# Four-sample attention and dynamic convolution on one core: the norm chain of the next sample, its input chunks, the moments and the start of the first sample are rearranged

## The chip, the cores and the metric

One core of a Trainium2 chip runs the whole program. The metric is device time in microseconds (us) of the launch; lower is better. The engines are named as in the profile: PE is TensorE, PEld its weight loads, DVE is VectorE, ACT is ScalarE, POOL is GpSimd and SP is SyncE, which here only issues DMAs. All tensors are float32.

## What is computed

The input x has 4 samples of 96 channels and 128 x 128 pixels. Two blocks follow each other:

```python
x = x + window_attention(group_norm(x, 32 groups))      # 8x8 windows, shifted by 4, 6 heads of 16 channels,
                                                        # relative bias, mask at the image edges, projection
x = x + dynamic_depthwise_conv7x7(group_norm(x, 32 groups))
# group_norm: one mean and one variance for each sample and each group of 3 channels, over all pixels
# dynamic conv: pooled = mean of the normed sample; two small layers give 49 taps per channel and sample
```

So each sample needs a norm over all of its pixels before its attention can begin, and a second norm over all of the attention's output before its convolution can begin.

## The kernel before

**Tiling.** A sample is 8 rows of windows (`ROWS`). A row is 4 units (`KU`) of 8 windows, and a unit is 2 groups of 4 windows, so a sample has 64 groups. In the code `k` is the unit in the row, `h` the group in the unit, `i = 2k + h`, `b` the sample, `r` the row, `n` and `ua` run over all groups and units. The result of the attention stays in SBUF (`x1`); the convolution is done there by matmuls against banded matrices of the taps (`tb`), 24 steps `g` of 4 channels, and then transposed out (64 steps `m`).

**The steady loop.** For each group PE transposes the probabilities (L1057, `transpose`), makes the scores of the group three ahead (L1044, `scores`, `AHEAD = 3`), makes keys and the projection (`h == 0`; L1027, L1077, L1078) or values and queries (`h == 1`; L1033, L1023), and multiplies probabilities by values (L1070, `attend`). DVE adds bias to the scores (L802), takes their maximum (L807), their sum after the exponential (L811) and its reciprocal (L815), and adds the projection to x (L825). POOL subtracts the maximum (L388) and multiplies by the reciprocal (L393), and adds up x and its squares for the second norm (L402, L403, `sums`). ACT normalises input (L476), does the exponential (L510), copies PE's results out of PSUM and squares x (L531). Each engine's order is written out by hand; semaphores join them, and every engine works strictly in its order.

**The next sample's norm.** SP loads the next sample in 32 chunks of 512 pixels (`load_chunk`), two in flight, in rows 0 to 6, and DVE takes moments of each (L744, `row_chunk`). In row 7, all at `i == 0`, DVE combines them (`gn_aggregate`, L751 to L759), PE averages over groups (`gn_group`, L1012), DVE makes the variance (`gn_variance`, L762 to L766); ACT takes the root (`gn_sqrt`, L466) and DVE makes the scale at `i == 1` (`gn_finish`, L770 to L782). PE waits in front of that group's `attend` until the variance is read out, because `gn_group` wrote into the bank of `attend`.

**Between attention and convolution.** `head(b + 1)` runs the first four groups of the next sample while the second norm of this one is made: `moments` (on PE, matmuls of x's sums with a column of ones, L1175 to L1186), `moments_group`, `mean_row`, `hidden` (L1199); DVE makes the taps (`conv_setup`, up to the copy L936 into `ex`); SP stores `ex` to DRAM and SP and ACT load it back as bands (`load_taps`, L263). PE fills the wait with 14 products whose result is not used (`warm_up(WARM_CONV)`, L1084). ACT and DVE meanwhile fill the edges of x1 with means (L631, L634, L941). Groups 4 to 6 of the next sample go on, spread over the convolution.

**The start.** The first sample is loaded whole; its norm waits for 19 constants (`s_const`). It then runs the same `head(0, True)` as the other samples, ahead of row 0, which goes on at unit 2.

## Time and profile before

| what | value |
|---|---|
| three runs, median (lowest, highest) | 1667.57 us (1662.45, 1667.60) |
| the profiled execution's own time | 1666.26 us |
| its span, first to last instruction | 1664.4 us |
| PE, ACT, DVE, POOL busy | 91%, 72%, 68%, 61% of the span |
| mean granted TensorE clock | 0.956 |
| chain that ended last, by engine | PE 61%, POOL 10%, DVE 8%, issue 6%, ACT 5%, DMA 4% |

The span holds an opening of about 100 us, four attentions of some 290 us, four convolutions of some 65 us with the wait ahead of each, and the turns from one sample to the next. A time of the profile is a start in us from the beginning of the span. Matmuls of 512 columns count as two records each. A wait is shown in square brackets: the idle time before an instruction and what ended it.

### The profile page before, as it was taken

How to read it: one execution, taken by the hardware profiler on the slowest of the kernel's cores; microseconds unless marked ns; L12 is line 12 of the kernel's file. 1: busy time of each engine (PE TensorE's matmuls, PEld its weight loads, DVE VectorE, ACT ScalarE, POOL GpSimd, SP SyncE). 2: the span in 40 equal slices, each digit the busy share in tenths (PEclk: the TensorE clock that was granted, in tenths of full speed). 3: DMA queues.
4: the chain of work that ended last, by engine and by line, in shares of the span. 5: the costliest groups of instructions: out<-in, count | busy, mean ns of one | idle time of the engine just before them, and what ended most of it. 6: DMA issues, size and time to landing. Idle time of an engine off the chain costs nothing.

```text
span 1664.4 us, 55293 instructions
## 1 busy us (share of the span) xinstructions
PE 1519.8 (91%) x22846; PEld 1102.2 (66%) x22846; DVE 1139.6 (68%) x1881; ACT 1201.8 (72%) x2012; POOL 1016.1 (61%) x829
## 2 busy tenths in 40 slices
PE   0689999989989999989988999998999999999896
PEld 0367777756667777767566777776757777777655
DVE  4558888875557888875554788886565677777444
ACT  0568898876368888877445889896745888989424
POOL 1368888863118888867013888885610888888400
PEclk9989999998999999988896999997899999999898
DMA  9103322212662223311454223221155311111065
GB/s 229 34 11 89 87 63 67 63 41 58 135 186 61 68 68 87 87 45 33 85 132 137 62 69 95 77 63 45 33 110 168 95 40 39 39 46 45 21 138 174
DMA packets 95198, 134.24 MB, mean 81 GB/s; under 512 B 18808, under 2 KB 68184, under 8 KB 94168
## 3 DMA queue, kind: packets, MB, share of 16 engines
q1 hardware_dynamic: 87656, 126.85, 30.0%
q10 hardware_dynamic: 7408, 5.61, 1.5%
q8 instruction: 82, 1.34, 0.3%
q14 instruction: 52, 0.43, 0.1%
HBM read 78.02 MB, written 27.70 MB: 64 GB/s over the span
## 4 chain that ended last, share of the span: by engine, by line
PE 61%; POOL 10%; DVE 8%; issue 6%; ACT 5%; DMA 4%; ACTq 3%; SPq 3%; POOLq 0%; DVEq 0%
PE ps_t L1057 9%; PE ps_s L1044 7%; PE ps_qk L1027 6%; PE ps_o L1070 6%; PE ps_vy L1078 5%; PE ps_vy L1077 5%; PE ps_qk L1023 5%; PE ps_vy L1033 5%; POOL area L388 4%; PE ps_t L1235 3%; SPq L263 2%; DVE area L802 2%; ACTq L665 2%; PE ps_qk L1235 2%; DVE mx L807 2%
## 5 line engine op out<-in xcount | busy, mean ns | idle before, releaser
L388 POOL TENSOR_TENSOR area<-area,mx 128x768 f32<-128x768 f32 x256 | 376.7, 1472 | 313.0 <-DVE mx L807 312.0
L393 POOL TENSOR_TENSOR area<-area,rc 128x768 f32<-128x768 f32 x256 | 376.6, 1471 | 139.3 <-DVE rc L815 139.3
L802 DVE TENSOR_TENSOR area<-ps_s,bias 128x768 f32<-128x768 f32 x256 | 245.0, 957 | 251.5 <-PE ps_s L1044 250.6
L510 ACT ACTIVATE area<-area 128x768 f32<-128x768 f32 x256 | 214.8, 839 | 86.4 <-POOL area L388 84.0
L807 DVE TENSOR_REDUCE mx<-area 128x12 f32<-128x768 f32 x256 | 243.7, 952 | 8.7
L811 DVE TENSOR_REDUCE sm<-area 128x12 f32<-128x768 f32 x256 | 241.4, 943 | 7.7 <-ACT area L510 7.4
L1057 PE MATMUL ps_t<-idn,area 128*128 128x128 f32 x1536 | 235.3, 292 | 11.9 <-issue 5.2
L514 ACT ACTIVATE area<-ps_t 128x768 f32<-128x768 f32 x256 | 203.7, 796 | 30.3 <-PE ps_t L1057 30.1
L1070 PEld LDWEIGHTS ps_o<-area,v 128*32 128x32 f32 x6144 | 130.3, 113 | 133.3 <-issue 86.3
L1077 PEld LDWEIGHTS ps_vy<-wp,area 96*128 96x128 f32 x1024 | 169.6, 197 | 65.8 <-issue 64.9
L1078 PE MATMUL ps_vy<-dg,xn 96*128 96x96 f32 x1024 | 202.9, 281 | 0.0
L1057 PEld LDWEIGHTS ps_t<-idn,area 128*128 128x128 f32 x1536 | 173.2, 147 | 41.4 <-issue 17.5
L1077 PE MATMUL ps_vy<-wp,area 96*128 96x96 f32 x1024 | 199.5, 277 | 0.8 <-ACT area L521 0.7
L495 ACT ACTIVATE kk<-ps_qk,qkb,qkm 96x512 f32<-96x512 f32 x256 | 184.2, 774 | 22.0 <-PE ps_qk L1027 22.0
L1070 PE MATMUL ps_o<-area,v 128*32 128x64 f32 x6144 | 172.9, 228 | 17.3 <-ACT area L514 9.0
L1044 PE MATMUL ps_s<-kk,q 32*64 32x128 f32 x6144 | 179.8, 288 | 5.6 <-DVE area L802 5.6
L1027 PE MATMUL ps_qk<-xn,wqkv 96*96 96x512 f32 x256 | 150.5, 672 | 12.7 <-ACT q L487 12.7
L1078 PEld LDWEIGHTS ps_vy<-dg,xn 96*128 96x128 f32 x1024 | 160.3, 198 | 0.0
L1033 PE MATMUL ps_vy<-wqkv,xn 96*64 96x48 f32 x4096 | 149.1, 227 | 3.4 <-DVE x L825 2.4
L1033 PEld LDWEIGHTS ps_vy<-wqkv,xn 96*64 96x64 f32 x4096 | 133.0, 140 | 28.0 <-issue 19.9
L1044 PEld LDWEIGHTS ps_s<-kk,q 32*64 32x64 f32 x6144 | 116.1, 135 | 53.4 <-issue 43.8
L1023 PE MATMUL ps_qk<-xn,wqkv 96*96 96x512 f32 x256 | 149.7, 668 | 0.0
(145 smaller groups left out, 2068.0 us busy)
## 6 DMA issues: line engine op xcount, KB each, us to landing
x<-x SPq DMA_DIRECT2D x64, 408.0 KB, 5.2
out<-x SPq DMA_DIRECT2D x60, 384.0 KB, 4.7
slab<-in_x SPq DMA_DIRECT2D x32, 576.0 KB, 7.0
chunk<-in_x SPq DMA_DIRECT2D x96, 192.0 KB, 2.4
area<-toep SPq DMA_DIRECT2D x96, 128.0 KB, 3.5
slab<-toep SPq DMA_DIRECT2D x80, 128.0 KB, 3.2
slab<-in_x SPq DMA_DIRECT2D x32, 192.0 KB, 6.5
x<-in_x SPq DMA_DIRECT2D x4, 768.0 KB, 16.7
```

The costliest lines, as they stand in the source:

```text
L388: nc.gpsimd.tensor_tensor(s[i % 4], s[i % 4], mx[i % 4][:].unsqueeze(2).broadcast_to([P, GH, N]), ALU.subtract).then_inc(s_sub, 1)
L393: nc.gpsimd.tensor_tensor(s[i % 4], s[i % 4], rc[i % 4][:].unsqueeze(2).broadcast_to([P, GH, N]), ALU.mult).then_inc(s_p, 1)
L802: tt(s[i % 4].rearrange("p (e j a) k -> p e j (a k)", e=2, a=2), ps_s[:, :, 0:2 * P].rearrange("p j (e n) -> p e j n", e=2), term, ALU.add ...
L807: nc.vector.reduce_max(mx[i % 4][:], s[i % 4], axis=AX.X).then_inc(s_max, 1)
L811: nc.vector.reduce_sum(sm[i % 2][:], s[i % 4], axis=AX.X).then_inc(s_sum, 1)
L1027: mm(ps_qk[0:C, :], wqkv[:, C:2 * C], xn[k], start=True, stop=True).then_inc(s_qkmm, 1)
L1033: last = mm(ps_vy[N * a:N * (a + 1), VH * wi:VH * (wi + 1)], xn[k][:, N * wi:N * (wi + 1)], wqkv[:, 2 * C + VH * a:2 * C + VH * (a + 1)], ...
L1044: last = mm(ps_s[N * w:N * (w + 1), j, P * e:P * (e + 1)], q[i][rows, N * wi:N * (wi + 1)], kk[i][rows, wi, :, :].rearrange("c a n -> c (a ...
L1057: last = nc.tensor.transpose(ps_t[:, e, P * j:P * (j + 1)], sv[:, at:at + P], idn[:])
L1070: last = mm(ps_o[BLK * j:BLK * (j + 1), N * wi:N * (wi + 1)], v[i][:, wi, BLK * j:BLK * (j + 1)], pt[:, at:at + N], start=True, stop=True)
L1077: mm(ps_vy[:, C * c:C * (c + 1)], ot[k % 2][:, P * c:P * (c + 1)], wp[:], start=True, stop=False)
L1078: last = mm(ps_vy[:, C * c:C * (c + 1)], xn[k][:, P * c:P * (c + 1)], dg[:], start=False, stop=True)
```

## The change

The edits, in the order of the program:

- **Start.** PE runs 24 products on `ones` (`WARM_START`) before it waits for the constants, and 2 more before row 0. The first sample has no `head`: row 0 begins at unit 0, with one product more ahead of each of its first 4 transposes.
- **Chunks.** None in row 0, six in each of rows 1 to 5, two in row 6.
- **Norm chain.** In row 6: DVE's `gn_aggregate` at `i == 4` (one reduction), ACT's new `gn_square` at `i == 4` and DVE's `gn_moments` at `i == 5`; `gn_group` and `gn_variance` at `i == 6`; `gn_sqrt` at `i == 7`. In row 7: `gn_scale` at `i == 0`, and at `i == 1` a copy from `gnx` to `gst` (`gn_hand_over`), which waits until the old scale has been used. Operations of two SBUF operands become operations with a scalar operand from SBUF (`ts`). In the first sample `gn_moments` stands behind the constants.
- **Head.** DVE reduces POOL's sums over their 4 columns (`sums_reduced`, into `mom`), so that PE has 12 one-column products in place of 18; all of them stand ahead of `queries`. ACT's square and root and the rows of means move forward, the edge columns come before the edge rows. Scores of group 4 move from the head to its end, behind `s_mrow` and `s_ex`; its bias and maximum go to `conv_setup`, its exponential and sum into the convolution, and those of group 5 are put later. `WARM_CONV` is 8 in place of 14. At `resume` the projection stands ahead of `keys`.

```diff
-WARM_CONV = 14
+WARM_CONV = 8
+WARM_START = 24
...
+            js = {(0, 0): [0], (1, 0): [1], (1, 1): [2], (2, 0): [3], (3, 0): [4], (3, 1): [5]}.get((k, h), [])
+            if isinstance(rr, int) and rr == ROWS // 2 - 1:
+                js = [j for j in js if odd == 0 and j < 2]
+            at = [6 * (odd - 1) + j for j in js]
...
+            def gn_square(n):                                   # ACT
+                act.wait_ge(s_bnst, CHUNKS * (n + 1))
+                means = bnst[:].rearrange("c n (h s) -> c s (n h)", h=2)[:, 1, :]
+                nc.scalar.activation(gch[:], means, ACT.Square).then_inc(s_gnsqd, 1)
...
+                both = bnst[:].rearrange("c n (h s) -> c s (n h)", h=2)[:, 1:3, :]      # gn_aggregate
+                link(nc.vector.reduce_sum(gnx[:, 0:2], both, axis=AX.X))
+            def gn_moments(b, link):
+                dve.wait_ge(s_gnsqd, b + 1)
+                link(nc.vector.reduce_sum(gnx[:, 2:3], gch[:], axis=AX.X))
+                link(ts(gnx[:, 3:4], gnx[:, 2:3], float(half), gnx[:, 1:2], ALU.mult, ALU.add))
+                ts(gnx[:, 12:13], gnx[:, 0:1], half / (H * W), None, ALU.mult)
+                ts(gnx[:, 13:14], gnx[:, 3:4], 1.0 / (H * W), None, ALU.mult).then_inc(s_gnst, 1)
...
-                link(nc.vector.tensor_copy(g[:, 6:7], src[:, 1:2]))
-                link(tt(g[:, 7:8], g[:, 4:5], g[:, 4:5], ALU.mult))
-                link(tt(g[:, 6:7], g[:, 6:7], g[:, 7:8], ALU.subtract))
-                ts(g[:, 8:9], g[:, 6:7], EPS, None, ALU.add).then_inc(var_ready, 1)
+                link(ts(g[:, 7:8], g[:, 4:5], g[:, 4:5], None, ALU.mult))
+                ts(g[:, 8:9], src[:, 1:2], g[:, 7:8], EPS, ALU.subtract, ALU.add).then_inc(var_ready, 1)
...
-                link(stt(g[:, 11:12], g[:, 10:11], g[:, 8:9], g[:, 9:10], ALU.mult, ALU.add))
+                link(ts(g[:, 11:12], g[:, 8:9], g[:, 10:11], g[:, 9:10], ALU.mult, ALU.add))
...
+            def gn_hand_over(b):
+                wait_past(dve, s_xn, UNITS * b)
+                nc.vector.tensor_copy(gst[:, 4:7], gnx[:, 4:7]).then_inc(s_gnok, 1)
...
+            def sums_reduced(b):                                # DVE, in head behind evac_y
+                dve.wait_ge(s_acc, SUMS * (b + 1))
+                nc.vector.reduce_sum(mom[:].rearrange("p (i c) -> p i c", i=2), acc, axis=AX.X).then_inc(s_mom, 1)
...
+                for i, w in enumerate(columns):                 # PE, moments: 5 edge columns of x1
+                    mm(ps_s[0:C, 0, 0:1], x1[:, BY - 1, :, w], ones[:, 0:1], start=i == 0, stop=False)
+                pe.wait_ge(s_mom, b + 1)
+                mm(ps_s[0:C, 0, 0:1], mom[:, 0:C], ones[:, 0:1], start=False, stop=True)
+                mm(ps_s[0:C, 0, 1:2], mom[:, C:2 * C], ones[:, 0:1], start=True, stop=False)
...
+                hidden(b - 1)                                   # PE, head: now ahead of transpose(3)
                 transpose(3, n + 3, 0)
                 pe.wait_ge(s_v, ua + 2)
                 val(ua + 2, 2)
                 attend(1, n + 3, ua + 1, 1)
+                pe.wait_ge(s_mrow, b)
+                pe.wait_ge(s_ex, b)
+                next_scores(b, 4)
...
+            for _ in range(WARM_START):                         # PE, ahead of the constants
+                mm(ps_t[:, 0, :], ones[:], ones[:, 0:1].broadcast_to([P, 512]), start=True, stop=True)
             pe.wait_ge(s_const, 16 * CONST_DMAS)
```

## Rows read from the trace of the kernel before

**Rows 1.** Busy time by engine in stretches: opening, steady row, two turns.

```profile
core 0: us, PE busy (x) PEld busy (x) DVE busy (x) ACT busy (x) POOL busy (x), PEclk, DMA share, GB/s
42.00:69.00 27.00, 16.55 (x120) 7.25 (x120) 14.70 (x42) 13.69 (x19) 5.86 (x5) 1.00 0.05 9
298.30:334.40 36.10, 35.69 (x644) 26.29 (x643) 29.11 (x44) 32.22 (x52) 31.81 (x26) 1.00 0.26 67
334.40:384.30 49.90, 42.49 (x717) 31.52 (x717) 37.57 (x63) 39.74 (x62) 36.54 (x30) 0.93 0.14 35
725.40:780.00 54.60, 49.05 (x718) 36.26 (x717) 37.70 (x64) 40.41 (x62) 36.55 (x30) 0.81 0.13 32
```

**Rows 2.** PE in order of time (start, us): `attend` around row 7, samples 0, 1.

```profile
298.30 0.65 PE L1070 MATMUL ps_o<-area,v 128*32 128x64 f32 x24
334.38 0.65 PE L1070 MATMUL ps_o<-area,v 128*32 128x64 f32 x24
345.12 1.07 PE L1070 MATMUL ps_o<-area,v 128*32 128x64 f32 x24 [2.51 <-DVE gst L766]
384.29 0.65 PE L1070 MATMUL ps_o<-area,v 128*32 128x64 f32 x24
725.42 0.65 PE L1070 MATMUL ps_o<-area,v 128*32 128x64 f32 x24
779.98 0.65 PE L1070 MATMUL ps_o<-area,v 128*32 128x64 f32 x24
```

**Rows 3.** DVE in order of time, two steps of the norm chain.

```profile
343.37 1.31 DVE L764 TENSOR_TENSOR gst<-gst 96x1 f32<-96x1 f32 x1
344.72 0.15 DVE L765 TENSOR_TENSOR gst<-gst 96x1 f32<-96x1 f32 x1
```

**Rows 4.** ACT in order of time: table loads around the root of row 7.

```profile
348.53 1.28 ACT L466 ACT_TABLE_LOAD   x1
349.82 0.20 ACT L466 ACTIVATE gst<-gst 96x1 f32<-96x1 f32 x1
353.45 1.28 ACT L510 ACT_TABLE_LOAD   x1
```

**Rows 5.** All engines in order of time: head of sample 0 to the convolution.

```profile
387.45 1.57 PE L1175 MATMUL ps_s<-ones,area 128*96 128x1 f32 x8
404.03 0.35 PE L1199 MATMUL ps_s<-w1s,col 96*96 96x24 f32 x2 [1.52 <-DVE col L920]
408.64 0.62 DVE L936 COPY chunk<-wr 96x896 f32<-96x896 f32 x1
411.81 2.83 ACTq L263 DMA_DIRECT2D slab<-toep  x4
418.71 1.99 PE L1235 MATMUL ps_qk<-x,slab 128*64 128x256 f32 x16 [1.54 <-DMA slab<-toep]
```

**Rows 6.** All engines in order of time: the opening and the first groups.

```profile
42.65 0.48 PE L1012 MATMUL ps_o<-gst,gm_w 96*96 96x2 f32 x2 [42.65 <-DMA cb<-in_cbias]
45.75 2.22 ACT L476 ACTIVATE xn<-slab,gst 96x512 f32<-96x512 f32 x3 [1.05 <-DVE gst L782]
69.04 1.54 PE L1057 MATMUL ps_t<-idn,area 128*128 128x128 f32 x6 [3.12 <-POOL area L393]
109.05 0.65 PE L1070 MATMUL ps_o<-area,v 128*32 128x64 f32 x24
```

**Rows 7.** All engines in order of time: the second sample's row 0.

```profile
491.87 0.65 PE L1070 MATMUL ps_o<-area,v 128*32 128x64 f32 x24
495.13 0.69 DVE L744 BATCH_NORM_STATS2 bnst<-chunk 96x6 f32<-96x512 f32 x1 [4.80 <-DMA chunk<-in_x]
504.72 0.65 PE L1070 MATMUL ps_o<-area,v 128*32 128x64 f32 x24
```

**Rows 8.** PE in order of time: the last sample, products and convolution.

```profile
1574.82 15.13 PE L1084 MATMUL ps_t<-bias,ones 128*128 128x512 f32 x28
1589.88 1.99 PE L1235 MATMUL ps_qk<-x,slab 128*64 128x256 f32 x16
```

More of the change, by code:

```diff
@@ L317, in row @@
                     for h in range(2):
-                        if not last and r < ROWS - 1:
+                        if not last:
                             for c, half, par in chunks_in(rr, odd, k, h):
@@ L330, in sample @@
                 wait_past(sp, s_out[0], 32 * b)
-                if not last:
-                    for k in range(2, KU):
-                        for c, half, par in chunks_in(0, 0, k, 0):
-                            load_chunk(b + 1, c, par)
                 row(b, 0, 1, last)
@@ L563, in row @@
                         else:
-                            if not last and isinstance(r, int) and r == ROWS - 1 and k == 0:
+                            if gn and k == 3:
                                 gn_sqrt(b + 1)
@@ L599, in head, with mean_rows @@
                 evac_ot(ua + 1, 1)
+            def mean_rows(b):
+                act.wait_ge(s_mrmm, b + 1)
+                for i in range(2):
+                    nc.scalar.activation(mrow[:, i, :], ps_s[:, 2, 0:C], ACT.Copy, scale=tokm[:, 2 + i:3 + i])
+                nc.scalar.activation(mrow[:, 2, :], ps_s[:, 2, 0:C], ACT.Copy).then_inc(s_mrow, 1)
             def moments_sqrt(b):
@@ L613, in sample @@
                     row(b, 2 * rr + 1, 1, rr, False)
[L614 removed]
+                row(b, ROWS - 2, 0, ROWS // 2 - 1, False, 0, not last)
                 row(b, ROWS - 1, 1, ROWS // 2 - 1, last)
@@ L636, in sample @@
                 pad.then_inc(s_rowpad, 1)
+                for part, by in ends:
+                    pad = nc.scalar.activation(x1[part, by, :, 1:BX],
+                                               mrow[part, 2, :].unsqueeze(2).broadcast_to([BLK, C, BX - 1]), ACT.Copy)
+                pad.then_inc(s_rowfull, 1)
                 act.wait_ge(s_toep[0], 16 * (b + 1))
@@ L873, in attention @@
                     gn_link[0] = chain(dve, s_gn, N_GN * (b + 1), N_GN)
-                row(b, 0, 0, False, not last, 2)
+                row(b, 0, 0, False, not last, first_unit(b))
                 row(b, 0, 1, False, not last)
@@ L1202, in sample @@
             def sample(b, last):
-                row(b, 0, False, 2)
-                with pe.Fori(1, ROWS - 1) as r:
+                row(b, 0, False, first_unit(b))
+                with pe.Fori(1, ROWS - 2) as r:
                     row(b, r, False)
+                row(b, ROWS - 2, False, 0, not last)
                 row(b, ROWS - 1, last)
```

238 lines of the change are left out of this document (102 added, 136 removed).

## The prediction

> **What bounds the kernel now.** I read the stretches first, then the order of time at the places where they differ. In a steady row PE is busy 35.69 of 36.10 us at the full level of its clock, ACT 32.22, POOL 31.81, DVE 29.11 [rows 1]. So PE sets the pace there, ACT is close behind with 3.9 us to spare in a row, and DVE has 7.0. Nothing in the change makes that row shorter. The reader should look at where PE falls behind that pace. The row from one `attend` to the eighth after it takes 334.38 - 298.30 = 36.08 us [rows 2], or 4.51 a group. The turn into the next sample takes nine groups, 40.6 us at that pace, but 384.29 - 334.38 = 49.91 after the first sample and 779.98 - 725.42 = 54.56 after the second [rows 2]; the third turn is like the second within 0.2 us. The losses are 9.3, 14.0 and 14.1, together 37.4 us. Their origin is one wait: `attend` sits idle 2.51 us for the variance [rows 2], and it runs for 1.07 us where the others take 0.65, so PE has come out of the wait at the low level (1.2 GHz). The clock column, 0.93 and 0.81 [rows 1], says that the second turn stays low for longer; that is why it loses 4.7 us more.
>
> The other places are the opening up to group 5, at 109.05 us [rows 6]; row 0 of the second sample [rows 7]; and the path from the head to the convolution, whose first matmul waits for the taps' DMA, not for PE [rows 5].
>
> **The norm chain.** Before, its links stand in one place and PE waits in front of `attend` until all are done. After, each link stands a group or more ahead of its reader: reduction at `i` 4, moments at 5, product and variance at 6 in row 6, root at 7, scale and copy in row 7. PE still waits for the variance at `i == 6`, but with `keys` and the projection between the product and that wait, about 3 us of PE work against about 0.6 of DVE's. Queued behind the wait is only that `attend`. The copy `gn_hand_over` waits for the last normalisation under the old scale, which ACT issues a group before; behind it in DVE's queue are one sum and its reciprocal, which POOL needs two groups later. I cost the PE wait at nothing; the cover is that distance.
>
> DVE's part: about ten small operations per turn. An operation of two SBUF operands took 1.31 us while POOL was running and 0.15 when it was not [rows 3]. The new ones read one tensor and a scalar operand. No row shows one of those beside a running POOL, so the price is between 0.15 and 1.31; I take 0.15, because the reductions and reciprocals of the steady row, which have one operand, run beside POOL without any stretch. Ten times 0.19 with the gap, 1.9 us over four groups, fits into DVE's spare 3.5.
>
> What stays is ACT's part. The root costs two table loads of 1.28 us and 0.20 [rows 4], 2.8 us, now in the steady row's last unit where ACT also normalises an edge and squares twice. Between nothing (3.9 us to spare in a row) and 2.8; I take 2.8, since ACT's copies for the next `keys` stand behind the load, and a delay there reaches PE within the unit. `gn_square` uses a function that the loop already mixes with the exponential, so it needs no table; a quarter of a us. The turns gain 37.4 - 3 x 2.8 = 29.0 us; from 19 (the clock falls in every turn, below) to 35.
>
> Here a rule of the Trainium skill weighs against the trace. The root follows its table load at 349.82 - 348.53 = 1.29 us [rows 4], with no gap after the load. The Trainium skill (ScalarE: Activation LUTs, What ACT_TABLE_LOAD costs) gives 1283 ns for the load and about 1380 more for a drain at every switch. By that a turn would keep 5.5 us, and the sum would end some 8 us later. The row shows the first part to the nanosecond and nothing of the second, so I don't use it.
>
> **The head.** 6 of 18 one-column products go, two records each. A record costs 1.57/8 = 0.196 us [rows 5], so 12 save 2.4. The squares no longer stand behind `queries` (two records of 512 columns, 2 us at the low level), the variance has two DVE links less, 0.4, and ACT's root comes ahead of two copies. Some of this is eaten: `hidden` stays behind `keys` and one `attend` in PE's order. Followed step by step from 384.29, I get `hidden` at 399.2 where it stood at 404.03 [rows 5]. From `hidden` to the first matmul of the convolution it is 418.71 - 404.03 = 14.7 us, through the copy into `ex` at 408.64 and the taps' issue at 411.81 [rows 5]. This path is the same afterwards, with one new wait: ACT issues half of the first taps, and behind the edge columns it now writes the edge rows at the very time when `ex` has landed in DRAM, 0.5 us late. The new reduction on DVE, 0.95 us by the maximum over as many elements, lies beside the products of x1's edge columns. The new wait of PE for `ex` puts scores of group 4 and 8 products behind it; these end about 1 us before or after the taps land, so they cost between nothing and 1. A turn gains 4.3 (from 2.4, the records alone, to 8, if PE keeps its clock through the shorter moments): 12.9 us for three.
>
> In the last sample the 14 products end at 1574.82 + 15.13 = 1589.95 and the convolution starts at once, at 1589.88 [rows 8]; the taps, 14.7 us behind `hidden` there too, would have been in at about 1589.2. Afterwards taps land 2.5 us earlier, 8 products are over well ahead of that, and PE waits idle and may begin at the low level. I take 1.5 us gained, from 3 gained to 2 lost.
>
> **The opening.** The first norm gets longer. Before, the group product starts as the constants arrive at 42.65, and ACT normalises at 45.75 [rows 6]. Now behind the constants stand ACT's first table load (1.28), its first root and square (0.45), four small DVE operations (0.65) and then the same product; some DVE links go, one copy comes: 2.3 us later. The 24 products of the start end at about 24 us once PE's clock is up (14 took 15.13 us even from the low level [rows 8]), and then PE is idle until 42.65. It comes out of much shorter waits at the low level [rows 2], so I give them nothing, and no cost either. Of the 6 products around the first transposes, three lie in the 3.12 us in which PE waits for POOL [rows 6], or stand 1 us beyond it; three cost 0.9 each.
>
> The gain lies behind. From the first transpose to `attend` of group 5 it took 109.05 - 69.04 = 40.0 us [rows 6]. Without the stop it is 2.5 (transpose, scores, keys, then `attend`), five steps of 4.51 and three products, 27.8. That is 12.2 less, and 2.3 + 1 go off for the later start: 9 us, from 5 to 14.
>
> **The chunks.** In row 0 of the second sample DVE waits 4.80 us for a chunk that is queued behind the output's stores [rows 7], and the projection's result, the values and the clock wait with it: 504.72 - 491.87 = 12.85 us for two steps [rows 7] that take 8.87 elsewhere, so 4.0 us lost there. With no chunk in row 0 that goes. The third sample's start is at the low level for another reason, all engines stand still ahead of it, and keeps its loss. A sixth chunk in rows 1 to 5 costs DVE 0.7 of its spare 7.0 us; nothing.
>
> **The sum.** 29.0 + 12.9 + 1.5 + 9 + 4.0 = 56.4. The profiled execution took 1666.26 us, 1.9 of it around its span of 1664.4, and is 1.3 below the median of the three runs. 1666.26 - 56.4 = 1610 us.
>
> **The rivals.**
>
> The clock falls at the turns all the same. ACT's 2.8 us reach PE in two waits, and a PE that waits comes out low. The price is what the second turn lost beyond the first, 4.7 us, three times, and 2 us at each of three convolutions that start after the wait for `ex`: 20 us, 1630. For it: the clock fell in all three turns. Against: the waits would be of 1 us each, not 2.5 in one. Chance 0.14.
>
> Operations with a scalar operand are held like those of two operands. Eight of them at 1.31 - 0.15 = 1.16 us, 9.3 a turn, less the 3.5 that DVE can spare in four groups: 5.8, three times, 17: 1627. For it: the trace shows none beside POOL. The Trainium skill (SBUF, Who interferes with whom) has VectorE hold the pair of ports that it shares with GpSimd for operations of two SBUF inputs, and in its two-port modes for those of one. By the first half the trace agrees (1.31 us beside 0.15), the second half is what this rival rests on. Chance 0.08.
>
> The start's products hold the clock. PE is busy 16.55 us between 42 and 69 at the low level [rows 1] (the column says 1.00 because no change of it has been recorded yet; the first transposes take 1.54 us). At the full level that work halves, of which 5 us lie ahead of the first scores: 1605. Chance 0.12.
>
> Slower: chunks late in every row. Six chunks share SP's queue with the copies of a row and the load of a slab. A wait as in row 0, 4.8 us, in each of rows 1 to 5 of three samples costs 15 x 4.8 = 72: 1610 + 72 = 1682. It decides from 56.4 / 15 = 3.8 us a row. Against: five chunks a row run the same way in rows 1 to 6 now, and a whole row takes 36.08. Chance 0.03.
>
> The start and the head give nothing, since other waits end at the same time: 1632. Chance 0.05.
>
> **How the numbers follow.** The forecast holds 0.56, with its bounds from about 1597 to 1624. The range takes in the cases at 1605, 1627, 1630 and 1632 and the low end: 1596 to 1634, and leaves out the slower case and what a good head and a fast opening would give together. A change of 0.3% is 5 us, about what a measurement of this kernel can tell from none. Faster by more than that: 0.95. Within it: 0.02. Slower: 0.03.
>
> **What would show it.** Nine steps from row 6's last `attend` should take 43 to 44 us at each turn, without a drop of the clock; two table loads should stand in rows 6 and 7 with PE waiting for ACT's copies behind them. `hidden` should stand 15 us behind the head's first `attend` in place of 19.7, and the convolution 30 behind it. `attend` of group 5 should be at about 100 us, after a first normalisation at 48. In the second sample's row 0 no DVE wait for a chunk. The forecast is wrong if the small DVE operations are stretched, if row 6 itself grows beyond 39 us, or if the first matmuls of the convolution run at half speed.

## The result, and the profile after

| | kernel before | changed kernel |
|---|---|---|
| median (lowest, highest), 4 runs each, us | 1665.01 (1659.41, 1667.60) | 1591.38 (1587.53, 1592.62) |
| ratio, 95% interval | | 0.9558 [0.9525, 0.9591] |
| profiled execution: time, span | 1666.26, 1664.4 | 1587.53, 1585.6 |
| PE busy, mean granted clock | 91%, 0.956 | 94%, 0.966 |

The change saves 73.6 us by the medians. The forecast was 56.4, and its range ended at 1596: the time lies 4.6 us below it. Ratios leave out four runs in a slow state, one of the version with the chain back in row 7 (7630.75 us) and three of the kernel before (1677 to 1684 us).

The page of the changed kernel: span, busy time, and the chain that ended last.

```profile
span 1585.6 us, 55156 instructions
...
PE 1489.0 (94%) x22810; PEld 1075.1 (68%) x22810; DVE 1131.8 (71%) x1857; ACT 1199.5 (76%) x2016; POOL 1015.5 (64%) x829
...
PE 63%; POOL 10%; ACT 7%; issue 7%; DVE 5%; ACTq 3%; DMA 3%; SPq 2%; POOLq 0%; DVEq 0%
```

Busy time in stretches, as in [rows 1]: the opening and the three turns (nine groups from row 6's last `attend` to the head's first).

```profile
core 0: us, PE busy (x) PEld busy (x) DVE busy (x) ACT busy (x) POOL busy (x), PEclk, DMA share, GB/s
42.00:69.00 27.00, 16.89 (x121) 7.92 (x122) 13.66 (x42) 12.59 (x19) 3.15 (x3) 0.50 0.05 8
...
324.06:366.11 42.05, 40.49 (x714) 30.05 (x713) 30.90 (x50) 39.12 (x63) 36.51 (x30) 1.00 0.17 41
695.48:737.45 41.97, 40.50 (x713) 30.05 (x712) 30.89 (x50) 39.01 (x63) 36.53 (x30) 1.00 0.17 41
1076.02:1117.99 41.97, 40.49 (x713) 30.05 (x712) 30.89 (x49) 39.03 (x63) 36.49 (x30) 1.00 0.17 41
```

All three turns run at the full clock, with PE busy for 40.5 of 42 us; the opening is at the low level and no busier than before.

PE of the changed kernel in order of time: the first turn, its head, the first matmul of the convolution (start, duration, line, shapes, then idle time and what ended it).

```profile
324.06 0.65 PE L1088 MATMUL ps_o<-area,v 128*32 128x64 f32 x24
...
326.79 1.10 PE L1045 MATMUL ps_qk<-xn,wqkv 96*96 96x512 f32 x2 [0.66 <-ACT q L488]
330.21 0.65 PE L1088 MATMUL ps_o<-area,v 128*32 128x64 f32 x24 [0.57 <-ACT area L515]
...
336.69 1.10 PE L1045 MATMUL ps_qk<-xn,wqkv 96*96 96x512 f32 x2 [0.33 <-ACT q L488]
...
366.11 0.65 PE L1088 MATMUL ps_o<-area,v 128*32 128x64 f32 x24
...
378.79 0.35 PE L1209 MATMUL ps_s<-w1s,col 96*96 96x24 f32 x2
...
393.72 1.99 PE L1246 MATMUL ps_qk<-x,slab 128*64 128x256 f32 x16 [0.31 <-DMA slab<-toep]
```

The wait of 2.51 us for the variance [rows 2] is gone. Three short waits for ACT are left, 1.56 us together. `hidden` (L1209) stands 12.7 us behind the head's first `attend`, where it stood 19.7 behind it. From there to the convolution it is 14.9 us, as before [rows 5]; in the other two heads 14.8 and 16.3.

Where the time went, in us saved. Each kernel was profiled a second time (below, "Both kernels once more"), which shows what a term read from one execution is worth.

| stretch | forecast | first two profiles | second two |
|---|---|---|---|
| opening, to `attend` of group 5 | 9 | 10.3 | 11.3 |
| three turns of nine groups | 29.0 | 33.2 | 25.2 |
| three heads, first `attend` to the convolution | 12.9 | 20.9 | 20.4 |
| second sample's first three steps | 4.0 | 3.6 | 1.6 |
| third sample's first three steps | 0 | 6.8 | 7.8 |
| last sample, last `attend` to the end | 1.5 | 0.0 | 0.9 |
| all else (convolutions up to the next first `attend`, rows) | 0 | 4.1 | 5.8 |
| span | 56.4 | 78.8 | 73.1 |

### The profile page after: what moved, and what is told of

The parts are those of the page before. It is cut to its first block, busy times and chain, and to the rows that moved or that the text cites. A ratio compares the mean times of both kernels' runs of the same rounds, so it can differ in the third digit from the quotient of the medians.

```text
span 1585.6 us, 55156 instructions
## 1 busy us (share of the span) xinstructions
PE 1489.0 (94%) x22810; PEld 1075.1 (68%) x22810; DVE 1131.8 (71%) x1857; ACT 1199.5 (76%) x2016; POOL 1015.5 (64%) x829
## 4 chain that ended last, share of the span: by engine, by line
PE 63%; POOL 10%; ACT 7%; issue 7%; DVE 5%; ACTq 3%; DMA 3%; SPq 2%; POOLq 0%; DVEq 0%
PE ps_t L1075 8%; PE ps_s L1062 7%; PE ps_qk L1045 6%; PE ps_o L1088 6%; PE ps_vy L1096 5%; PE ps_vy L1095 5%; PE ps_qk L1041 5%; PE ps_vy L1051 5%; POOL area L386 5%; PE ps_t L1246 4%; PE ps_qk L1246 2%; ACTq L673 2%; DVE area L811 2%; PE ps_t L1102 2%; PE ps_o L1246 2%
## 5 line engine op out<-in xcount | busy, mean ns | idle before, releaser
L1075 PE MATMUL ps_t<-idn,area 128*128 128x128 f32 x1536 | 226.6, 284 | 8.9 <-issue 5.4
L1095 PEld LDWEIGHTS ps_vy<-wp,area 96*128 96x128 f32 x1024 | 165.9, 193 | 63.6 <-issue 62.8
L1088 PEld LDWEIGHTS ps_o<-area,v 128*32 128x32 f32 x6144 | 125.8, 110 | 121.0 <-issue 74.6
L1096 PE MATMUL ps_vy<-dg,xn 96*128 96x96 f32 x1024 | 199.4, 277 | 0.0
L1095 PE MATMUL ps_vy<-wp,area 96*128 96x96 f32 x1024 | 195.8, 273 | 0.8 <-ACT area L522 0.7
L1075 PEld LDWEIGHTS ps_t<-idn,area 128*128 128x128 f32 x1536 | 166.6, 142 | 37.3 <-issue 16.2
L1088 PE MATMUL ps_o<-area,v 128*32 128x64 f32 x6144 | 167.4, 223 | 7.2 <-ACT area L515 6.5
L1096 PEld LDWEIGHTS ps_vy<-dg,xn 96*128 96x128 f32 x1024 | 156.8, 194 | 0.0
L1062 PEld LDWEIGHTS ps_s<-kk,q 32*64 32x64 f32 x6144 | 114.5, 133 | 56.2 <-issue 50.2
L1045 PE MATMUL ps_qk<-xn,wqkv 96*96 96x512 f32 x256 | 143.2, 642 | 9.9 <-ACT q L488 9.8
L1051 PEld LDWEIGHTS ps_vy<-wqkv,xn 96*64 96x64 f32 x4096 | 130.5, 138 | 24.9 <-issue 19.8
L1041 PE MATMUL ps_qk<-xn,wqkv 96*96 96x512 f32 x256 | 146.3, 654 | 0.0
```

The lines of the kernel that those rows point to most:

```text
L1045: mm(ps_qk[0:C, :], wqkv[:, C:2 * C], xn[k], start=True, stop=True).then_inc(s_qkmm, 1)
L1051: last = mm(ps_vy[N * a:N * (a + 1), VH * wi:VH * (wi + 1)], xn[k][:, N * wi:N * (wi + 1)], wqkv[:, 2 * C + VH * a:2 * C + VH * (a + 1)], ...
L1062: last = mm(ps_s[N * w:N * (w + 1), j, P * e:P * (e + 1)], q[i][rows, N * wi:N * (wi + 1)], kk[i][rows, wi, :, :].rearrange("c a n -> c (a ...
L1075: last = nc.tensor.transpose(ps_t[:, e, P * j:P * (j + 1)], sv[:, at:at + P], idn[:])
L1088: last = mm(ps_o[BLK * j:BLK * (j + 1), N * wi:N * (wi + 1)], v[i][:, wi, BLK * j:BLK * (j + 1)], pt[:, at:at + N], start=True, stop=True)
L1095: mm(ps_vy[:, C * c:C * (c + 1)], ot[k % 2][:, P * c:P * (c + 1)], wp[:], start=True, stop=False)
```

## The experiments

All start from the changed kernel, but for one that starts from the kernel before. Ratios are to the kernel before, run beside each; their intervals are some 0.01 wide, so a verdict on a few us rests on the stretches of the trace.

### The norm chain: its place, the form of its operations, its root

**The chain back in row 7**, operations as changed:

```diff
-                        if stats and six and i == 6:            # DVE; PE, ACT alike
-                            gn_variance(b + 1, gn_link[0])
                         if stats and final and i == 0:
+                            gn_aggregate(b + 1, gn_link[0])
+                            gn_moments(b + 1, gn_link[0])
...
+                            gn_variance(b + 1, gn_link[0])      # behind row_sum, as before
```

> The changed kernel with the norm chain in row 7 again, all at i = 0, still with scalar operands (only gn_square stays in row 6). PE waits for the variance in front of attend. The forecast laid the turns' loss to this place, 29 us of it won by the spread, and put the head's gain down to its own fewer products: then the turns go from 42.0 back to about 48 to 53 us, less the two-operand delays, the heads stay at 27.7, and the time rises by 20 to 29 to 1611 to 1620. Rival, the head won most because PE now comes into it at the full level: then the heads lose 2 to 4 us each as well, and the time rises by 30 to 40, to 1621 to 1631. Third case, the form of the operations made the loss, not their place: turns at 43 to 44, time 1595.

Measured 1603.26 us (median of three runs), ratio 0.9637. The turns took 43.9, 50.0 and 46.6 us in place of 42.0, together 14.6 more. PE in order of time, first turn and second:

```profile
328.75 0.30 PE L1028 MATMUL ps_o<-gnx,gm_w 96*96 96x2 f32 x2 [0.36 <-DVE gnx L765]
330.30 0.65 PE L1086 MATMUL ps_o<-area,v 128*32 128x64 f32 x24 [1.25 <-DVE gnx L770]
330.88 0.87 PE L1073 MATMUL ps_t<-idn,area 128*128 128x128 f32 x6
...
703.46 0.65 PE L1086 MATMUL ps_o<-area,v 128*32 128x64 f32 x24 [1.31 <-DVE gnx L770]
704.04 1.37 PE L1073 MATMUL ps_t<-idn,area 128*128 128x128 f32 x6
```

The kernel before has two waits there, that of 2.51 us for the variance [rows 2] and one for the moments, ahead of the group product:

```profile
342.15 0.45 PE L1012 MATMUL ps_o<-gst,gm_w 96*96 96x2 f32 x2 [2.92 <-DVE gst L759]
```

Both are back, but shorter: 0.36 us for the moments, with ACT's squares already made and one reduction in place of most of the old operations, and 1.25 us for the variance, half of the old wait. After 1.25 us PE went on at the full level (transposes in 0.87 us), after 1.31 us in the next turn at the low one (1.37). The first turn lost 1.9 us, the second 8.0, so most of the second's loss is that fall. The heads took 28.4, 28.0 and 29.0: 85.4 in sum, inside what the changed head takes from run to run (82.5 to 86.2, below). And PE was at the full level at the head's first `attend` in the kernel before too (0.65 us, [rows 2]). So the rival of the clock in the heads is out.

**The old operations, in the new place:**

```diff
-                link(ts(g[:, 7:8], g[:, 4:5], g[:, 4:5], None, ALU.mult))
-                ts(g[:, 8:9], src[:, 1:2], g[:, 7:8], EPS, ALU.subtract, ALU.add).then_inc(var_ready, 1)
+                link(nc.vector.tensor_copy(g[:, 6:7], src[:, 1:2]))
+                link(tt(g[:, 7:8], g[:, 4:5], g[:, 4:5], ALU.mult))
+                link(tt(g[:, 6:7], g[:, 6:7], g[:, 7:8], ALU.subtract))
+                ts(g[:, 8:9], g[:, 6:7], EPS, None, ALU.add).then_inc(var_ready, 1)
...                                  # and stt for ts in three places
```

> The changed kernel with the spread kept and the old form of the small operations: two SBUF operands again (square, subtraction, sum of square roots, minus mean), two links more in each chain. With the chain put back into row 7 and the new form kept, the turns lost only 14.6 of the 33.2 us between the two kernels, so the form must hold some of the rest if it counts in its new place too. Theory, the distance covers it (as the forecast had it): turns stay within 1 us of 42.0 each, time within 4 us of 1591. Rival, the operations are stretched to 1.3 us beside POOL and PE waits: four of them, 4 us a turn, 12 us in all, 1603, and the heads 1 to 2 us longer each for the same operations in the second norm.

Measured 1601.22 us, ratio 0.9607. Row 6 and turn together grew by 4.6, 1.7 and 1.7 us, 8.0 in all. All engines in order of time, the first row 6:

```profile
319.78 0.99 POOL L401 TENSOR_TENSOR area<-area 128x384 f32<-128x384 f32 x1
...
320.23 0.57 DVE L770 TENSOR_TENSOR gnx<-gnx 96x1 f32<-96x1 f32 x1
...
320.74 1.47 POOL L386 TENSOR_TENSOR area<-area,mx 128x768 f32<-128x768 f32 x1
320.83 1.39 DVE L771 TENSOR_TENSOR gnx<-gnx 96x1 f32<-96x1 f32 x1
...
322.46 0.35 PE L1090 MATMUL ps_o<-area,v 128*32 128x64 f32 x7 [1.56 <-DVE gnx L772]
```

Each operation of two SBUF operands ends when the POOL operation beside it ends: 320.80 against 320.77, 322.22 against 322.21. In the changed kernel the same square, with a scalar operand, runs in the midst of one:

```profile
318.94 0.99 POOL L401 TENSOR_TENSOR area<-area 128x384 f32<-128x384 f32 x1
...
319.19 0.21 DVE L769 TENSOR_SCALAR gnx<-gnx 96x1 f32<-96x1 f32 x1
```

In this run, the kernel before and the changed one, 26 such operations of one element a row began beside a POOL operation, and all ended 0.01 to 0.02 us after it; 58 that began beside none took 0.15 to 0.22 us. So the distance alone does not cover the chain: PE waits 1.56 us even in the new place. Place and form are both needed. The heads, whose second norm has the old operations here too, did not grow (83.8 in sum): that part of the rival fell. The old operations of the moments, behind the wait of 2.92 us, were not put into the new place.

**A second root**, its result unused, in row 7:

```diff
+                        if not last and isinstance(r, int) and r == ROWS - 1 and i == 3:
+                            nc.scalar.activation(gnx[:, 14:15], gnx[:, 8:9], ACT.Sqrt)
```

> The changed kernel with a second root on ACT in row 7 at i = 3, whose result is not used: two table loads and a root more in each of three turns. The forecast let ACT's 2.8 us reach PE in full, but a turn kept only 1.4 us over the pace of the steady row (nine steps in 42.0 against 40.6). Theory, ACT's slack takes half of it: each turn plus 1.4, to 43.4, time plus 4, 1595. By the forecast's price: plus 2.8 each, 44.8, time plus 8, 1599. Rival, the slack is used up by the first root: plus 2.8, and waits long enough to put the clock down: plus 5 each, 1606.

Measured 1598.21 us, ratio 0.9607. The turns took 44.2, 45.6 and 44.1: 2.1, 3.6 and 2.2 more, for 2.76 us of ACT's time. ACT in order of time:

```profile
323.16 1.28 ACT L462 ACT_TABLE_LOAD   x1
324.46 0.20 ACT L462 ACTIVATE gnx<-gnx 96x1 f32<-96x1 f32 x1
327.44 1.28 ACT L511 ACT_TABLE_LOAD   x1
345.75 1.28 ACT L578 ACT_TABLE_LOAD   x1
347.74 1.28 ACT L511 ACT_TABLE_LOAD   x1
```

Only in the middle turn did the clock fall as well (one group there took 5.6 us in place of 4.1). With one root a turn stands 1.4 us over the steady pace; the second root costs 2.1 without that fall. The forecast's rule (all of it reaches PE) fits the second root better than the first.

### The head: products and order

**18 products on PE again, without DVE's reduction:**

```diff
-                pe.wait_ge(s_mom, b + 1)
-                mm(ps_s[0:C, 0, 0:1], mom[:, 0:C], ones[:, 0:1], start=False, stop=True)
-                mm(ps_s[0:C, 0, 1:2], mom[:, C:2 * C], ones[:, 0:1], start=True, stop=False)
+                for w in range(UP):
+                    mm(ps_s[0:C, 0, 0:1], acc[:, 0, :, w], ones[:, 0:1], start=False, stop=w == UP - 1)
+                for w in range(UP):
+                    mm(ps_s[0:C, 0, 1:2], acc[:, 1, :, w], ones[:, 0:1], start=w == 0, stop=False)
```

> The changed kernel with PE's 18 one-column products in place of DVE's reduction and 12 products. The forecast gave 2.4 us a head for these records alone, and the heads won 7.0 each. By records alone the stretch from the head's first attend to the convolution goes from 27.7 to 30.1 and the time rises by 7 to 1598. Rival, few columns put PE's clock down and fewer of them kept it up: the stretch goes to 32 or more, plus 13 us or more, 1604. Third case, the reduction on DVE came later than the products that it saved: unchanged or shorter.

Measured 1601.68 us, ratio 0.9638. From the head's first `attend` to the convolution: 30.6, 30.9 and 31.3 against 27.6, 27.7 and 28.0, or 3.2 us a head. But that profile of the changed kernel is near the low end: over the thirteen runs with the changed head as it is, the three heads took 82.5 to 86.2 us together, 84.4 on average. Against the average the products are worth 2.8 us a head. PE in order of time; the two lines at 370.92 and 372.33 stand where the changed kernel has two products of 0.38 and 0.46:

```profile
369.23 1.83 PE L1187 MATMUL ps_s<-ones,x 128*96 128x1 f32 x10
370.92 1.55 PE L1190 MATMUL ps_s<-ones,area 128*96 128x1 f32 x8
372.33 1.55 PE L1192 MATMUL ps_s<-ones,area 128*96 128x1 f32 x8
373.74 1.55 PE L1195 MATMUL ps_s<-ones,area 128*96 128x1 f32 x8
```

**The old order, with 12 products:**

```diff
-                queries(ua + 3, 1, 3)                 # PE
-                moments_group(b - 1)
-                attend(1, n + 1, ua, 0)
-                transpose(2, n + 2, 0)
-                mean_row(b - 1)
+                queries(ua + 3, 1, 3)
+                moments_square(b - 1)
+                attend(1, n + 1, ua, 0)
+                transpose(2, n + 2, 0)
+                moments_group(b - 1)
...                                  # hidden behind val again
-                moments_sqrt(b - 1)                   # ACT
                 evac_ot(ua, 0)
                 evac_pt(2 * ua + 2)
                 evac_k(ua + 3, 1)
+                moments_sqrt(b - 1)
```

> The changed kernel with the old order in the head: the products of squares behind queries, mean_row and hidden one group later on PE, square, root and rows of means later on ACT; 12 products as in the changed kernel. The forecast gave the order some 2 us a head. By that the stretch from the head's first attend to the convolution goes from 27.7 to 30, time plus 6, 1597. Rival, the order carries the larger part of the 7.0: 32 us, time plus 13, 1604.

Measured 1603.23 us, ratio 0.9627. The stretch took 32.8, 31.6 and 31.8: 4.3 us a head for the order against the first profile, 3.9 against the average of thirteen. DVE and ACT in order of time, the variance and the root in the old order:

```profile
377.88 0.21 DVE L770 TENSOR_SCALAR gst<-ps_s,gst 96x1 f32<-96x1 f32 x1
...
379.31 1.44 ACT L496 ACTIVATE kk<-ps_qk,qkb,qkm 96x512 f32<-96x512 f32 x2 [1.22 <-PE ps_qk L1045]
380.76 1.28 ACT L611 ACT_TABLE_LOAD   x1
```

and in the changed kernel:

```profile
375.16 0.21 DVE L770 TENSOR_SCALAR gst<-ps_s,gst 96x1 f32<-96x1 f32 x1
...
375.36 1.28 ACT L611 ACT_TABLE_LOAD   x1
```

In the old order the variance is ready at 378.1, but ACT stands ahead of the copy of the keys, waits 1.22 us for PE, and loads the table only at 380.8, 2.7 us after the variance. In the changed kernel the load starts as the variance is written. The variance itself also comes later in the old order, 11.7 us behind the head's first `attend` in place of 9.3. The kernel before has the same pattern; its variance is ready at 399.1:

```profile
399.90 1.44 ACT L495 ACTIVATE kk<-ps_qk,qkb,qkm 96x512 f32<-96x512 f32 x2 [1.07 <-PE ps_qk L1027]
401.36 1.28 ACT L603 ACT_TABLE_LOAD   x1
```

Products and order together, 3 x (2.8 + 3.9) = 20.1 us, account for the heads' gain against the average, 104.2 - 84.4 = 19.8.

### The sample's start: chunks, order, the end of the loop

**Chunks 0 and 1 in row 0 again:**

```diff
-            at = [6 * (odd - 1) + j for j in js]
+            at = [6 * (odd - 1) + j + 2 for j in js]
+            if isinstance(rr, int) and (rr, odd) == (0, 0):
+                at = [k - 2] if h == 0 and k >= 2 else []
```

> The changed kernel with chunks 0 and 1 back in row 0, loaded at the start of the sample, six in each of rows 1 to 5, none in row 6. The forecast gave the move of the chunks 4.0 us in the second sample alone, and nothing in the third. By that the first three steps of the second sample's row 0 go from 13.4 back to 17, those of the third stay at 14.5, and the time rises by 4 us to 1595. Rival, the 6.8 us that the third sample's start won also come from the chunks (a wait that puts PE at the low level): its three steps go back to 21 and the time rises by 10 to 1601.

Measured 1594.78 us, ratio 0.9583. The second sample's three steps went from 13.4 to 19.3, the third's stayed (14.4). DVE waits for a chunk as in [rows 7]:

```profile
471.48 0.69 DVE L757 BATCH_NORM_STATS2 bnst<-chunk 96x6 f32<-96x512 f32 x1 [4.77 <-DMA chunk<-in_x]
```

So the chunks cost the second sample 5.9 us here, and the third nothing.

**Keys ahead of the projection at `resume`:**

```diff
                             if resume:
                                 queries(ua + 2, 0, 0)
-                                pe.wait_ge(s_y, ua - 1)
-                                project(ua - 1, (k - 1) % KU)
                             if not (last and k >= 2):
                                 keys(ua + 2, k % 2, (k + 2) % KU)
+                            if resume:
+                                pe.wait_ge(s_y, ua - 1)
+                                project(ua - 1, (k - 1) % KU)
```

> The changed kernel with keys ahead of the projection again where a sample goes on behind the convolution (resume). The forecast gave this order nothing: time within 2 us of 1591. Rival, the order is worth the 1.0 us that each of the three starts won between the out transposes and the first attend: plus 3 us, 1594. Third case, the order also keeps PE out of a wait at the third sample's start and with it the clock: plus 8 to 10, 1600.

Measured 1598.03 us, ratio 0.9600. From a convolution's first matmul to the next sample's first `attend`: 73.6, 84.1 and 71.8 us in place of 71.6, 79.6 and 70.9. Of the 4.4 in the middle, 2.8 are a longer stop at the end of the loop (8.25 us of idle PE against 5.44). Two of the samples win 0.4 back in the next steps. So the order is worth about 1 us a sample, between 0.5 and 1.6, and the third sample's start does not hang on it. The stop differs by itself: it was 6.98 us in the changed kernel's second profile.

**Both at once:**

> The changed kernel with both undone at once: chunks 0 and 1 in row 0 and keys ahead of the projection. Each alone left the third sample's start at 14.4 to 14.5 us for three steps, where the kernel before has 21.3. Theory: only together they keep PE at the low level there, since the projection, the chunk and the values then wait for each other: the third sample's start goes to 19 to 21 and the second's to 17 to 19; time plus 13 to 17, 1604 to 1608. Rival: the 6.8 us come from the longer stop at the loop's end or from the head, not from these two: the third start stays at 14.5, time plus 8, 1599.

The edit is the two diffs above. Measured 1598.57 us, ratio 0.9615; the three steps 16.9, 14.3 and 13.0 for second, third and fourth sample. The theory fell: the third start stays short.

**Samples 1 and 2 written out**, in the changed kernel and in the kernel before:

```diff
-            with pe.Fori(1, B - 1) as b:          # on every engine
+            for b in range(1, B - 1):
                 sample(b, False)
```

> The changed kernel with samples 1 and 2 written out in place of a loop over them. Between them all engines stand still for about 5 us in both kernels, and in one run for 8. Theory: the end of the loop costs that time and the clock of the third sample's start, so the stretch from convolution to the first attend of the third sample goes from 47.1 to 39.8 as in the other two, and the three steps behind it from 14.5 to 13.4: minus 8 us, 1583. Rival: the longer program is fetched late elsewhere, or the engines wait there for the stores of the output all the same: no change, 1591.

Measured 1581.56 us, ratio 0.9498, 9.8 us less by the medians; the intervals of the two ratios touch, but the stretches agree. To the third sample's first `attend` 70.9 us in place of 79.6, and 13.35 for the three steps. (In the profiled execution 3.3 us of that were lost again in the opening, which differs by as much between runs.) PE in order of time, there:

```profile
832.98 0.60 PE L1264 MATMUL ps_o<-idn,x 128*96 128x128 f32 x4
834.55 0.85 PE L1075 MATMUL ps_t<-idn,area 128*128 128x128 f32 x6 [0.97 <-DVE x L974]
```

> The kernel before with samples 1 and 2 written out in place of the loop. Theory: the stop at the loop's end puts PE at the low level, and only then does the third sample's start take 21.3 us for three steps: without it 13 (as the fourth sample's) to 17 (as the second's), and 42 in place of 50 us from the convolution to its first attend: 12 to 16 us less, ratio 0.991 to 0.993. Rival: the start is slow for its chunk alone and stays at 21: 8 us less, 0.995.

The kernel before, written out: 1652.85 us, ratio 0.9956 [0.9923, 0.9990], so some 7 us less, between 2 and 13. To the third sample's first `attend` 72.3 us in place of 81.8, but the three steps still take 18.4. DVE waits 4.94 us for a chunk there, so the chunk of row 0 costs the third sample some 5 us as well, with no stop ahead of it. The theory, 13 to 17 us for the three steps, fell.

**Both kernels once more, unchanged:**

> The kernel before, unchanged, profiled a second time. Undoing the chunks, the order at resume or both in the changed kernel gave nothing of the 6.8 us back that the third sample's start won (14.3 to 14.5 us for three steps against 21.3). Theory: the 21.3 belong to that one execution, since the clock after the stop at the loop's end comes back sooner or later by chance: here 14 to 18. Rival: it belongs to the kernel: 21 again.

> The changed kernel, unchanged, profiled a second time, to see which stages differ by themselves. Theory: turns, heads and rows repeat within 0.5 us; the opening (98.4 to 102.1 in the runs so far) and the stretch over the loop's end (47.1 to 51.8) differ by up to 4 us, and the third sample's start by less than 1. Rival: the heads or the turns differ by over 1 us too, and the terms read from single profiles are no better than that.

Measured 1660.73 us (span 1658.9) and 1587.61 us (span 1585.8). The third start took 21.6 us again in the one and 13.8 in the other: it belongs to the kernel. But the turns of the kernel before took 51.1, 50.0 and 50.2, where [rows 2] have 49.9, 54.6 and the third like the second: how long a fall of the clock lasts differs from execution to execution. The heads of the changed kernel took 28.9, 26.5 and 28.4, 1.3 us apart from the first profile at most.

PE of the kernel before, second profile, in order of time at the third start, and then the run with both undone:

```profile
884.51 1.54 PE L1057 MATMUL ps_t<-idn,area 128*128 128x128 f32 x6 [6.44 <-issue]
...
897.73 1.15 PE L1044 MATMUL ps_s<-kk,q 32*64 32x128 f32 x24
...
903.65 1.54 PE L1057 MATMUL ps_t<-idn,area 128*128 128x128 f32 x6
```

```profile
843.56 1.53 PE L1081 MATMUL ps_t<-idn,area 128*128 128x128 f32 x6 [6.39 <-issue]
...
856.78 0.93 PE L1068 MATMUL ps_s<-kk,q 32*64 32x128 f32 x24
...
860.31 0.88 PE L1081 MATMUL ps_t<-idn,area 128*128 128x128 f32 x6
```

After nearly the same stop PE does the same work with the same waits for 13 us. Then the scores come up to speed in the run with both undone (0.93 in place of 1.15 us, and 0.88 for the transposes behind them), while the kernel before is still at the low level 19 us after the stop (1.54). Why is open.

### The opening

**No products, and 48 of them** (`WARM_START = 0` and `= 48` in place of 24):

> The changed kernel with WARM_START = 0: no products before the constants. The forecast gave these products nothing, because PE stands idle for some 20 us behind them and queries then run at 1.9 us, the low level, with them as without. By that the time stays within 3 us of the changed kernel (1591) and attend of group 5 stays at 98.7 us. Rival, the products hold the clock: that attend moves back by about 5 us, to 104, and the time to 1596.

> The changed kernel with WARM_START = 48 in place of 24, so that the products end shortly before the group product (at about 45, where 24 end at 24). Without any products attend of group 5 came at 99.7 against 98.7, no more than the openings of other runs differ. Theory: the products gave nothing only because 20 us of standing still lie behind them; without that pause PE keeps the full level, queries run at 1.1 us in place of 1.9, and attend of group 5 comes 4 to 5 us earlier, at 94: time 1587. Rival: the wait of some 5 us for the first normalised input, behind the group product, puts PE down all the same: attend at 99, time 1591.

Measured 1591.38 us (ratio 0.9579) and 1593.63 (0.9572); `attend` of group 5 at 99.7 and 100.4. Neither differs: over the runs that left the opening alone it came between 98.4 and 102.1. PE with 48 products:

```profile
46.73 0.30 PE L1030 MATMUL ps_o<-gnx,gm_w 96*96 96x2 f32 x2 [2.52 <-DVE gnx L765]
49.33 0.74 PE L1035 MATMUL ps_vy<-idn,gst 96*128 96x96 f32 x2 [2.30 <-DVE gst L791]
...
50.28 1.92 PE L1041 MATMUL ps_qk<-xn,wqkv 96*96 96x512 f32 x2
```

The long pause is gone, but two waits of 2.5 and 2.3 us remain behind the products, and `queries` run at the low level (1.92) all the same.

### Versions that beat both

The samples written out, 14 products ahead of the last convolution alone, squares and moments of the first sample ahead of the constants:

```diff
+                warm_up(WARM_LAST if last else WARM_CONV)     # WARM_LAST = 14
...
-            set_up_norms()
             gn_moments(0, link)                                # DVE; ACT's gn_square(0) likewise
+            set_up_norms()
```

> Samples 1 and 2 written out, 14 products in place of 8 ahead of the last convolution alone, and in the first sample the squares and moments ahead of the wait for the constants. Theory: the loop's end gives 8 us, the last convolution starts at the full level and gives 2 (its first to last matmul from 34.2 to 32), the opening's shorter chain gives 2 (attend of group 5 about 2 us earlier): 1591 less 12, 1579. Rival: the last convolution and the opening give nothing: 1583.

Measured 1574.21 us, ratio 0.9465 [0.9434, 0.9497]. The group product starts at 42.80, when the constants are in, and `attend` of group 5 at 96.8, 1.6 us earlier than the earliest above. From the last convolution's first matmul to PE's last: 61.6 us against 64.5.

With PE kept busy through the opening:

```diff
+            hold(WARM_START)              # 46; hold() runs the products on ones
             pe.wait_ge(s_const, 16 * CONST_DMAS)
             gn_group(0)
+            hold(3)
             y_constant(0)
+            hold(2)
```

> As the run before, and PE kept busy through the opening: 46 products ahead of the constants, 3 between the group product and y_constant, 2 behind it. Theory: PE comes to queries at the full level, attend of group 5 is 4 to 6 us earlier than in the run before: 1574. Rival: something else than PE sets the opening, or the products themselves delay queries: same as the run before, within 2 us, 1579 to 1581.

Measured 1569.96 us, ratio 0.9437 [0.9405, 0.9468]. `queries` now run at the full level:

```profile
48.27 1.02 PE L1042 MATMUL ps_qk<-xn,wqkv 96*96 96x512 f32 x2
```

but `attend` of group 5 came at 94.7, only 2.1 us earlier than in the run before, where 4 to 6 had been expected.

The same with nine small DVE operations moved behind the first groups:

```diff
             for i in range(AHEAD - 1):
                 next_sum(0, i)
+            set_up_scales(rest)             # the part of set_up_rest behind the bias
```

> The version with PE held through the opening, and the nine small DVE operations on the second block's scales (1.9 us, between the bias and the first scores' bias) moved behind the first groups. Theory: they stand on the way to the first transposes, so attend of group 5 comes 1.9 us earlier, 92.8, time 1568. Rival: POOL or the products ahead of the first transposes end there anyway: no change, 1570.

Measured 1567.26 us, ratio 0.9430 [0.9387, 0.9472]: not to be told from the run before, and `attend` of group 5 at 95.1. The rival was right. This version and the one before it are the fastest here, some 21 us ahead of the changed kernel by ratio (0.9558 - 0.9430, of 1665).

## Why the prediction missed

Three terms, the heads, the third sample's start and all else, brought 18.9 us more than their forecast in the first two profiles and 21.1 in the second two. They carried the time out of the range.

**Heads, 12.9 forecast, 20.9 and 20.4 measured: the term that was mis-sized most.** The step "a turn gains 4.3" placed `hidden` 14.9 us behind the head's first `attend`; it stands 12.7 behind it. The products are worth 2.8 where a record's price gave 2.4, so that part was nearly right. The order is worth 3.9 where the rest gave some 2, and this is the share that failed: the forecast put the root "ahead of two copies", and missed that ahead of the copy of the keys ACT also waits for PE. From `hidden` on 14.7 were forecast, and at most 1.5 more for two new waits; 14.8 to 16.3 were measured. In the third head, at 16.3, the convolution waits for no tap: the 8 products end last, 9.87 us long.

**Third sample's start, 0 forecast, 6.8 and 7.8 measured.** "Keeps its loss" was wrong. Written out, the kernel before shows a chunk's cost of some 5 us there too. But chunks put back into the changed kernel did not bring the loss back, alone or with the old order. What this step missed is therefore open; it is known only that the clock stays down longer there in the kernel before.

**All else, 0 forecast, 4.1 and 5.8 measured.** The projection ahead of keys at `resume` was given nothing, without a reason, and is worth about 1 us at each of three samples; the rest was not taken apart.

**Turns, 29.0 forecast, 33.2 and 25.2 measured.** The sum was right within what two profiles of the kernel before differ by. "Their origin is one wait" was not: beside the 2.51 us for the variance PE stands idle 2.92 us for the moments, in the same group. The change takes both away, so the gain did not suffer. Two sizes were off. The root leaves 1.4 us a turn, not 2.8. And the 37.4 lost in the kernel before was one execution's value: 29.5 by the second profile (151.3 for 27 groups, less 121.8 at the steady pace). The two offset each other in part, which is luck. "The cover is that distance" was true of the new operations only: with the old form PE waits 1.56 us there.

**The price of the operations** was taken rightly, 0.15 to 0.27 us beside a running POOL. The Trainium skill (SBUF — State Buffer, Who interferes with whom) has VectorE and GpSimd exclude each other on a shared pair of ports for operations of two SBUF inputs. The trace agrees (1.39 us, up to the end of POOL's operation). Its other half, on the two-port modes for one input, was the base of the rival at 1627, and did not show in these operations.

**The drain of the table load** was left out rightly. The root follows its load at 324.46 - 323.16 = 1.30 us, and a second root, with two loads 2.76 us of ACT's time, cost a turn 2.1 us where the clock did not fall. The Trainium skill (ScalarE: Activation LUTs, What ACT_TABLE_LOAD costs) adds some 1380 ns to each; by an estimate from that page the second root would take 5.5 us of ACT's time (2.76 and twice 1.38).

**Chunks, opening, start products, last sample.** The chunks gave 3.6 and 1.6 for 4.0; put back, they cost 5.9. No chunk was late in the rows that now have six: these took 36.0 to 36.2 us. The opening gave 10.3 and 11.3 for 9, inside its bounds: the step from `attend` of group 3 to that of group 4 fell from 17.9 us to 4.8. No run puts the head back into the first sample, so this rests on the stretches alone. The products of the start gave nothing, as forecast, but not only for the pause behind them: 48 gave nothing either, and two shorter waits follow them. The last sample was to gain 1.5 and gained 0.0 and 0.9, less than it varies: in runs that leave it alone it took 101.9 to 107.3 us. As the forecast feared, the 8 products end before the taps are in, PE waits 4.82 us, and the convolution begins at the low level.

```profile
1499.08 5.42 PE L1102 MATMUL ps_t<-bias,ones 128*128 128x512 f32 x11
1509.31 3.68 PE L1246 MATMUL ps_qk<-x,slab 128*64 128x256 f32 x16 [4.82 <-DMA slab<-toep]
```

In [rows 8] the same 16 records take 1.99 us behind 14 products.

## What to carry to other kernels

A small chain between engines needs both a distance from its reader and operations that other engines can't hold; with one of the two alone PE waited 1.25 to 1.56 us here, and a wait of that length can cost several more through the clock. Where a root or another function stands in an engine's order can count more than how long it takes: in the old order of the head its table load began 2.7 us after its input was there, 1.22 of them a wait of the copy ahead of it and the rest the copy. And read a term from two executions before it is put into a sum: a turn of the unchanged kernel differed by up to 4.6 us, the three heads of the changed one by up to 3.7 over thirteen runs.

## What had not been expected of the hardware

Two waits of PE of nearly one length, 1.25 and 1.31 us, with the same work around them, left the clock at the full level once and at the low one once. A DVE operation of one element a row from two SBUF operands lasts until the POOL operation beside it ends (1.39 and 0.57 us above; the 1.31 of [rows 3] began at 343.37, beside a POOL operation of 1.47 from 343.20), 26 times out of 26. And at the end of the loop over samples PE stands still for 5.2 to 8.3 us (in the first profile of the changed kernel DVE for 2.7 and ACT for 3.0, PE for 5.4): written out, the two kernels are some 10 and 7 us faster by their ratios.
